# Row-table fills on the sync engine, register loads as steps of their own, three-operand normalisation, new step orders

### What does this kernel compute?

```python
x = L0_attn_x                                        # (8, 256, 128)
x = _layernorm(x + attention(x))                     # rotary, 16 heads, 4 KV heads of 64
x = _layernorm(x + xd @ wd.T + bias)                 # x and weight rounded to a 6-bit grid, blocks of 32
x = _layernorm(x + local + global_)                  # 8 local heads in segments of 64, 4 heads over segment means
logits = tokens @ Wr + br; expert = argmax(logits)   # 8 experts, one per token
h = relu(tokens @ W1[expert] + b1[expert])
x = _layernorm(x + (h @ W2[expert] + b2[expert]) * max_prob)
```

### What was edited?

The eight fills of the table move from ScalarE's list to the sync engine's, behind the fetch of batch 1. The register loads of expert numbers leave the `z_up` steps and become steps `z_e`, with the wait for the table. The normalisations and the conversion of `slot` are written as `scalar_tensor_tensor`. All eight step lists are reordered (the four of the turn are shown, and part of what the TensorE tail has that is new).

```diff
 PE_ORDER = """
-    Q.5' w.0' Peven.1' O.0' S.3' Podd.1' w.1' f_xdT.0'' Q.6' w.2' f_F.0'' Peven.2' Q.7' S.4' Podd.2' O.1' X.0 w.3'
-    w.4' t_x2T.0'' Peven.3' S.5' Podd.3' t_QK.0'' w.5' w.6' K.0 Peven.4' O.2' t_V.0'' S.6' Podd.4' O.3' w.7'
-    t_SL.1'' t_SL.0'' O.4' Peven.5' t_Gp.0'' S.7' t_SG.0'' Podd.5' w.8' w.9' t_PL.0'' O.5' t_OL.0'' Peven.6' K.1
-    t_oLT.0'' Podd.6' t_Y3.0'' Peven.7' Q.0 O.6' Q.1 t_x3T.0'' Podd.7' S.0 O.7' t_LG.0'' V.0 Q.2 f_Wo.0' f_Wo.1' S.1
-    Q.3 t_pos.0'' Peven.0 Q.4 S.2 Podd.0
+    Q.4' S.2' Podd.0' w.0' Q.5' w.1' Peven.1' O.0' S.3' Podd.1' f_xdT.0'' Q.6' f_F.0'' w.2' w.3' Peven.2' Q.7' S.4'
+    Podd.2' w.4' w.5' O.1' Peven.3' t_x2T.0'' X.0 S.5' Podd.3' t_QK.0'' w.6' w.7' Peven.4' O.2' t_V.0'' S.6' Podd.4'
+    O.3' w.8' t_SL.1'' t_SL.0'' O.4' Peven.5' t_Gp.0'' S.7' t_SG.0'' Podd.5' K.0 t_PL.0'' O.5' t_OL.0'' Peven.6' K.1
+    t_oLT.0'' Podd.6' t_Y3.0'' Peven.7' Q.0 O.6' Q.1 Podd.7' t_x3T.0'' S.0 O.7' w.9' t_LG.0'' V.0 Q.2 f_Wo.0'
+    f_Wo.1' S.1 t_pos.0'' Q.3 Peven.0
 """
 PE_TAIL = """
...
+    Peven.7' O.6' Podd.7' t_pos.0'' O.7' f_Wo.0' f_Wo.1' z_e.0' z_e.1' z_e.2' z_e.3' z_T.0' z_T.1' z_up.0' z_T.2'
+    z_hT.0' z_e.4' z_up.1' z_T.3' f_xdT.0' z_e.5' z_up.2' f_F.0' z_T.4' z_hT.1' z_e.6' z_up.3' z_down.0' t_x2T.0'
+    z_e.7' z_up.4' t_QK.0' z_T.5' z_down.1' t_V.0' t_SL.1' t_SL.0' z_hT.2' t_Gp.0' z_e.8' z_up.5' t_SG.0' z_hT.3'
...
 """
 ACT_ORDER = """
-    Vsb.0' exp.2' exp.3' PTeven.0' PTodd.0' exp.4' exp.5' w.0' oT.0' PTeven.1' PTodd.1' f_xdTsb.0'' exp.6' exp.7'
-    w.1' w.2' PTeven.2' PTodd.2' exp.8' exp.9' t_x2Tsb.0'' xT.0 w.3' PTeven.3' oT.1' w.10' w.4' PTodd.3' t_qL.0''
-    exp.10' exp.11' PTeven.4' oT.2' w.5' PTodd.4' w.11' oT.3' exp.12' exp.13' t_expL.1'' oT.4' t_expL.0'' w.6'
-    PTeven.5' w.12' w.7' PTodd.5' t_expG.0'' t_pLT.0'' t_pLT1.0'' exp.14' exp.15' w.8' PTeven.6' oT.5' t_oLTsb.0''
-    t_oGT.0'' w.13' PTodd.6' PTeven.7' kd.0 PTodd.7' oT.6' t_x3Tsb.0'' oT.7' t_lexp.0'' w.9' empty.0' exp.0 exp.1
+    exp.3' Vsb.0' PTeven.0' PTodd.0' exp.4' exp.5' w.0' w.1' PTeven.1' PTodd.1' f_xdTsb.0'' exp.6' exp.7' PTeven.2'
+    oT.0' w.2' w.3' w.10' PTodd.2' exp.8' exp.9' oT.1' PTeven.3' xT.0 w.4' w.5' t_x2Tsb.0'' PTodd.3' exp.10'
+    t_qL.0'' exp.11' PTeven.4' w.11' oT.2' w.6' w.12' w.7' PTodd.4' oT.3' w.8' exp.12' exp.13' t_expL.1'' t_expL.0''
+    oT.4' PTeven.5' PTodd.5' t_expG.0'' t_pLT.0'' t_pLT1.0'' exp.14' exp.15' PTeven.6' t_oLTsb.0'' t_oGT.0'' oT.5'
+    w.13' PTodd.6' PTeven.7' kd.0 oT.6' t_x3Tsb.0'' PTodd.7' oT.7' w.9' exp.0 exp.1 t_lexp.0'' exp.2
 """
 DVE_ORDER = """
-    qrt.7' max.8' max.9' f_norm.1'' t_means.0'' rsums.4' xTlo.0 max.10' max.11' w.0' rsums.5' krt.0 t_kL.0'' w.1'
-    max.12' t_vL.0'' max.13' t_sL.1'' t_sL.0'' t_G.0'' w.2' t_sG.0'' rsums.6' max.14' max.15' w.3' t_softG.0''
-    t_oL.0'' rsums.7' krt.1 t_stats.2'' qrt.0 w.4' w.5' w.6' t_norm.2'' qrt.1 max.0 max.1 t_route.0'' t_route.1''
-    w.7' rsums.0 w.8' w.9' qrt.2 f_stats.0' max.2 max.3 qrt.3 f_norm.0' f_quant.0' rsums.1 qrt.4 max.4 max.5
-    f_quant.1' f_quant.2' rsums.2 qrt.5 max.6 max.7 qrt.6 f_stats.1' rsums.3 t_slot.0''
+    rsums.3' f_norm.1'' max.8' qrt.7' max.9' rsums.4' xTlo.0 t_means.0'' max.10' max.11' t_kL.0'' w.0' max.12'
+    rsums.5' max.13' w.1' w.2' t_vL.0'' t_sL.1'' rsums.6' t_sL.0'' t_G.0'' max.14' t_sG.0'' max.15' krt.0 w.3'
+    t_softG.0'' t_oL.0'' rsums.7' krt.1 w.4' w.5' t_stats.2'' qrt.0 t_norm.2'' qrt.1 max.0 max.1 w.6' w.7' w.8'
+    t_route.0'' t_route.1'' w.9' qrt.2 rsums.0 f_stats.0' max.2 max.3 qrt.3 f_norm.0' f_quant.0' rsums.1 qrt.4 max.4
+    max.5 f_quant.1' f_quant.2' rsums.2 qrt.5 max.6 max.7 qrt.6 f_stats.1' t_slot.0''
 """
 POOL_ORDER = """
-    norm.4' qrope.6' qrope.7' norm.5' norm.6' f_norm.1'' w.0' f_res.0' norm.7' krope.0 t_stats.2'' qrope.0 brows.0''
-    qrope.1 norm.0 f_stats.0' qrope.2 qrope.3 f_norm.0' f_z.0' norm.1 qrope.4 f_xd.0' norm.2 qrope.5 f_stats.1'
-    norm.3 t_scatter.0''
+    w.0' norm.6' f_res.0' norm.7' krope.0 t_stats.2'' qrope.0 qrope.1 norm.0 qrope.2 f_stats.0' f_norm.0' f_z.0'
+    norm.1 qrope.3 qrope.4 f_xd.0' norm.2 qrope.5 f_stats.1' norm.3 norm.4 qrope.6 f_norm.1' brows.0'' qrope.7
+    t_scatter.0'' norm.5
 """
@@ -618,6 +619,10 @@
                 sp.dma_start(x_res[:], x[bass.ds(b, 1)].rearrange("a (t p) d -> p (a t) d", p=P)).then_inc(xres_ready, 16)
 
             fetch(1, 0)
+            sp.wait_ge(rows_zeroed, 10)
+            for e in range(E):
+                sp.dma_start(rows_by_expert[e * REGION:(e + 1) * REGION, :].rearrange("(a p) r -> p a r", p=P),
+                             empty[:].unsqueeze(1).to_broadcast([P, REGION // P, ROW])).then_inc(emptied, 16)
             fetch_residual(1, 0)
             fetch(2, 1)
             with sp.Fori(2, B - 1) as i:
@@ -1020,6 +1025,10 @@
                     mm(T1[:, 0:TT * E], ones_r[:], flat(0, TT), start=False, stop=True)
                     mm(T1[:, TT * E:3 * E], ones_r[:], flat(1, 2), start=True, stop=False)
                     mm(T1[:, TT * E:3 * E], ones_r[:], flat(2, 3), start=False, stop=True).then_inc(posp_ready, 1)
+                if kind == "z_e":
+                    pe.wait_ge(table, TABLE)
+                    for j in (2 * c, 2 * c + 1):
+                        zexpert[j] = pe.value_load(ztab[0:1, j:j + 1], min_val=0, max_val=E - 1)
                 if kind == "z_T":
                     pe.wait_ge(xblk_ready[c], 32)
                     if c == 0:
@@ -1036,13 +1045,12 @@
                         pe.wait_ge(w1_hi_ready, 4)
                         pe.wait_ge(w1_lo_ready, 4)
                         pe.wait_ge(exp_ready, B * HEADS * TT)
-                        pe.wait_ge(table, TABLE)
                     if c >= 2:
                         pe.wait_ge(zh_ready, c - 1)
                     pe.wait_ge(zhi_ready, c + 1)
                     pe.wait_ge(zlo_ready, c + 1)
                     for q in range(2):
-                        e = zexpert[2 * c + q] = pe.value_load(ztab[0:1, 2 * c + q:2 * c + q + 1], min_val=0, max_val=E - 1)
+                        e = zexpert[2 * c + q]
                         of = lambda w: w[:, bass.ds(e, 1), :].rearrange("p a n -> p (a n)")
                         at, o = slice(q * P, (q + 1) * P), pS[:, c % 2, q * HID:(q + 1) * HID]
                         mm(o, first_rows[:], of(b1_rows), start=True, stop=False)
@@ -1253,11 +1261,6 @@
 
                     act.wait_ge(route, n(b, RSTEPS, 3))
                     s.activation(lexp[:], lsub[:], ACT.Exp).then_inc(lexp_ready, 1)
-                if kind == "empty" and first(b):
-                    act.wait_ge(rows_zeroed, 10)
-                    for e in range(E):
-                        s.dma_start(rows_by_expert[e * REGION:(e + 1) * REGION, :].rearrange("(a p) r -> p a r", p=P),
-                                    empty[:].unsqueeze(1).to_broadcast([P, REGION // P, ROW])).then_inc(emptied, 16)
                 if kind == "z_hi":
                     act.wait_ge(zTp_ready, c + 1)
                     if c == 0:
@@ -1427,8 +1430,8 @@
                     else:
                         dve.wait_ge(scattered, n(b, TT * 16, 0))
                 for t in range(TT):
-                    v.tensor_scalar(dst[:, t, 0:D], y[i][:, t, :], mean[i][:, t:t + 1], rstd[i][:, t:t + 1], ALU.subtract,
-                                    ALU.mult).then_inc(xa_ready[i], 1)
+                    v.scalar_tensor_tensor(dst[:, t, 0:D], y[i][:, t, :], mean[i][:, t:t + 1],
+                                           rstd[i][:, t:t + 1].to_broadcast([P, D]), ALU.subtract, ALU.mult).then_inc(xa_ready[i], 1)
 
             def step(b, kind, c):
                 T0, T1 = pT[0], pT[1]
@@ -1610,7 +1613,7 @@
                     dve.wait_ge(row_ready, n(b, 1, 1))
                     if not first(b):
                         dve.wait_ge(scattered, n(b, TT * 16, 0))
-                    v.tensor_copy(slot[:], row_no[:]).then_inc(slot_ready, 1)
+                    v.scalar_tensor_tensor(slot[:], row_no[:], 1.0, row_no[:], ALU.mult, ALU.max).then_inc(slot_ready, 1)
                 if kind == "z_table":
                     count = [0]
 
@@ -1674,8 +1677,8 @@
                     dve.wait_ge(zmean_ready, c + 1)
                     dve.wait_ge(zrstd_ready, c + 1)
                     for q in range(2):
-                        v.tensor_scalar(xblk[2 * c + q][:, 0:D], zy[:, c % 2, q, :], zmean[:, q:q + 1], zrstd[:, q:q + 1],
-                                        ALU.subtract, ALU.mult).then_inc(zfin_ready, 1)
+                        v.scalar_tensor_tensor(xblk[2 * c + q][:, 0:D], zy[:, c % 2, q, :], zmean[:, q:q + 1],
+                                               zrstd[:, q:q + 1].to_broadcast([P, D]), ALU.subtract, ALU.mult).then_inc(zfin_ready, 1)
             sweep(dve, DVE_ORDER, DVE_TAIL, step)
 
 
```

(59 more changed lines are left out.)

### What did one profiled run look like?

How to read it: one execution, slowest core, us unless ns; L and a number is a source line. 1 busy time by engine, 2 the same in 40 slices (tenths; PEclk the granted TensorE clock), 3 DMA queues, 4 the chain that set the end, 5 groups by cost and what they waited for, 6 DMA issues and landing times.

```text
span 585.0 us, 11886 instructions
## 1 busy us (share of the span) xinstructions
PE 474.0 (81%) x3563; PEld 353.7 (60%) x3563; DVE 390.8 (67%) x1123; ACT 303.7 (52%) x913; POOL 273.8 (47%) x276
## 2 busy tenths in 40 slices
PE   1897802898888997998799879988998887488895
PEld 1664602666755775677567756766675555257784
DVE  2457503877596769767876787687858965567554
ACT  3377501677356745774566557745665662134241
POOL 2355301646365536455535564457345632203466
PEclk9999965899898999999999999998999997599998
DMA  6500299000000000000000000000000000210000
GB/s 191 183 2 2 74 275 224 1 2 19 2 2 9 21 2 0 9 18 1 9 0 18 0 9 0 18 0 9 0 11 1 11 1 14 60 39 7 22 26 23
DMA packets 31279, 19.24 MB, mean 33 GB/s; under 512 B 3093, under 2 KB 29758, under 8 KB 31244
## 3 DMA queue, kind: packets, MB, share of 16 engines
q10 hardware_dynamic: 15488, 8.11, 6.0%
q1 hardware_dynamic: 14604, 8.83, 5.4%
q0 software_dynamic: 1152, 1.87, 1.0%
HBM read 8.67 MB, written 10.63 MB: 33 GB/s over the span
## 4 chain that ended last, share of the span: by engine, by line
issue 28%; DVE 24%; PE 21%; POOL 14%; ACT 5%; ACTq 4%; DMA 1%; DVEq 1%; SPq 0%; POOLq 0%
POOL probs L710 5%; PE pS L867 5%; DVE negmax L1465 5%; ACTq L1259 4%; ACT probs L1190 3%; PE pF L910 3%; PE pP L881 3%; DVE qrt L1457 3%; POOL out L748 2%; PE pO L895 2%; DVE xa L1430 2%; POOL xb L685 2%; POOL krope L699 1%; POOL rstd L678 1%; POOL zrstd L744 1%
## 5 line engine op out<-in xcount | busy, mean ns | idle before, releaser
L710 POOL TENSOR_TENSOR probs<-probs,rsums 128x1024 f32<-128x1024 f32 x64 | 121.1, 1893 | 150.9 <-DVE rsums L1472 148.5
L1190 ACT ACTIVATE probs<-pS,negmax 128x256 f32<-128x256 f32 x256 | 117.4, 471 | 79.0 <-DVE negmax L1465 53.5
L1198 ACT ACTIVATE probsT<-pP 128x512 f32<-128x512 f32 x128 | 76.9, 601 | 81.6 <-PE pP L881 79.8
L867 PE MATMUL pS<-kd,qrope 64*128 64x256 f32 x512 | 78.5, 428 | 25.9 <-ACT probs L1190 25.6
L1465 DVE TENSOR_REDUCE negmax<-pS 128x2 f32<-128x512 f32 x128 | 82.7, 683 | 19.3 <-PE pS L867 19.1
L881 PE MATMUL pP<-cst,probs 128*128 128x128 f32 x512 | 83.8, 288 | 7.4 <-POOL probs L710 3.7
L881 PEld LDWEIGHTS pP<-cst,probs 128*128 128x128 f32 x512 | 56.6, 144 | 31.9 <-issue 27.0
L895 PE MATMUL pO<-probsT,V 128*64 128x256 f32 x512 | 72.6, 406 | 0.8 <-ACT oT L1204 0.6
L867 PEld LDWEIGHTS pS<-kd,qrope 64*128 64x128 f32 x512 | 46.9, 197 | 42.6 <-ACT probs L1190 29.9
L705 POOL TENSOR_TENSOR qrope<-qrt 128x256 f32<-128x256 f32 x64 | 47.3, 744 | 19.4 <-DVE qrt L1457 17.7
L796 PE MATMUL pQ<-xT_hi,wq_hi 128*128 128x256 f32 x128 | 43.0, 336 | 13.3 <-DVE qrt L1457 12.5
(11 more groups left out here) (281 smaller groups left out, 951.3 us busy)
## 6 DMA issues: line engine op xcount, KB each, us to landing
rows_by_expert<-empty ACTq DMA_DIRECT2D x8, 990.0 KB, 11.3
x_in<-in_L_attn_x SPq DMA_DIRECT2D x8, 128.0 KB, 2.2
w<-in_L_ffn_W SPq DMA_DIRECT2D x1, 1024.0 KB
x_res<-in_L_attn_x SPq DMA_DIRECT2D x8, 128.0 KB, 2.1
probs<-rows_by_expert SPq DMA_DIRECT2D x15, 66.0 KB, 1.9
wq<-in_L_attn_Wq SPq DMA_DIRECT2D x1, 512.0 KB, 6.5
wo<-in_L_attn_Wo SPq DMA_DIRECT2D x1, 512.0 KB
kd<-rows_by_expert SPq DMA_DIRECT2D x7, 66.0 KB, 1.8
```

Source lines behind the costliest of these rows:

```text
L710: g.tensor_tensor(probs[:, c % 2], probs[:, c % 2], rsums[:, c % 2, :].unsqueeze(2).to_broadcast([P, 2 * TT, N]), ALU.mult).then_inc(probs ...
L867: last = mm(pS[:, h, t * N:(t + 1) * N], qrope[rows, c % 2, t * P:(t + 1) * P], kd[rows, kv, :], start=True, stop=True)
L1190: s.activation(probs[:, pair % 2, k, :], pS[:, h, t * N:(t + 1) * N], ACT.Exp, bias=negmax[:, pair % 2, k:k + 1], accum_out=psums[:, pair ...
L1198: s.activation(probsT[:, c % 2, h, :], pP[:], ACT.Copy).then_inc((pTeven_ready, pTodd_ready)[h], 1)
```

### What were the times without the change?

| | before |
|---|---|
| median of 3 runs | 585.82 us (581.40 to 586.93) |
| profiled execution: its time, its span | 587.34 us, 585.0 us |
| PE busy | 474.0 us (81%) |
| DVE busy | 390.8 us (67%) |
| ACT busy | 303.7 us (52%) |
| POOL busy | 273.8 us (47%) |

### What happened to the run time?

The kernel now needs 4.3% less time.

The changed kernel takes 559.94 us (557.54 to 560.19, 4 runs) against 584.85 us (581.40 to 586.93, 4 runs) before: the ratio is 0.957, 95% interval 0.952 to 0.963. The profiled execution took 557.54 us, with a span of 555.3 us.

A forecast was written before the change was run, and what follows sets the result against it. TensorE was taken to bound most of the kernel, but not the stretch where the change acts hardest. Sum: 585.8 - 24 (stall) - 3 (clock) - 4.5 (instruction forms) = 554 us, range 541 to 567.

The forecast's parts named there:

- The stall of ScalarE's queue: Turn 1, ScalarE's eight row-table transfers: sending them from the sync engine takes off 24 of the 25.16 us.
- TensorE's lower clock behind them: Behind the stall, granted clock 0.52 for 13.5 us with 9.05 us of matmul: about 3 us taken back.
- 4.5 us for the three-operand instructions: VectorE's slot conversion and xrow normalisation: 9.3 and 8.6 us off VectorE, about a quarter, 4.5 us, counted as time.
- Nothing for the new step orders: Step lists and register loads: counted as nothing, since they move work within queues that stay in order.
- The way to the slower side: New order: eight turns each losing 4.1 us to a late buffer or result give 587 us; slower by over 1%: 0.03.
- The other danger: The 8 MB of fills beside the first batch's compute may delay other transfers: a smaller loss, called possible.

### Why was the prediction right in the main and missed in two steps?

The forecast was 554 us, from 541 to 567, and faster; measured were 559.94 us against 584.85.

**The stall of ScalarE's queue: right in its mechanism, some 3 us too large.** The forecast took 24 us for the 25.16 us in which ScalarE sent eight fills ahead of its exponentials, and 3 us for TensorE's lower clock behind them. This is the main cause of the outcome. The fills moved alone took the kernel from 585.96 to 562.06 us, by 23.9, and put back into the changed kernel they raised it from 559.94 to 582.99 us (one run). Between the profiled executions the first two turns shorten by 27.7 us with the fills alone, and that this is near the 27 forecast is luck: 3.2 us of it lie in a first stretch (70.7 to 67.5 us) that ends before TensorE stalls, and that stretch is as short (67.7 us) in the changed kernel with the fills back on ScalarE. The stretch with the stall shortened by 24.5 us. The forecast sized the stall by ScalarE's queue, but TensorE, which had an output projection left to run when the queue stopped, waited 22.06 us; that this makes the difference was read from the trace and not tried. The fills still take 25.33 us to send, but from a queue on which no computation waited.

The Trainium skill, page "DMA: Bandwidth & Descriptors", section "Issuing engines are not separate DMA queues", says that issuing from several engines saves only the sequencer's time, which it calls usually small relative to the DMA. Here it was not small: a fill landed 11.3 us after its issue (median), sending all eight held ScalarE for 25.16 us, about 3.1 us each, and moving them gained nearly that time.

**4.5 us for the three-operand instructions: wrong.** The forecast read the 1504 ns of a two-element conversion, rightly, as a wait, but took it that the new form would not wait, in the conversion and in the normalisation of xrow: 9.3 + 8.6 us off VectorE, a quarter of it as time. (The 8.6 adds up means of instructions that overlap: 16 times 882 ns is 14.1 us, where their busy time was 10.8.) VectorE's busy time rose, from 390.8 to 394.2 us. With the old forms back in the changed kernel the time was 560.11 us, the same, and the old copy took 169 ns; with the old step lists the new form took 1499 ns on average. In these traces such an instruction waits, in either form, when it starts during GpSimd's 1.9 us product (scaling of the probabilities) or its 0.7 us rotary addition, or 0.04 us ahead of them. The lists decide whether they do: the new ones freed the conversion and caught the second xa normalisation of each turn instead, 2.25 us for two halves where 0.6 is its length alone. Against a memset of GpSimd the form does matter: 1.03 us against 3.41 us for a pair, once in the kernel with the old step lists, and not in the changed one, whose memsets stand elsewhere.

The Trainium skill, page "SBUF — State Buffer", section "Who interferes with whom", has this rule: a VectorE instruction with two inputs in SBUF contends with a GpSimd instruction that reads SBUF and not with one that only writes, while copy, cast and tensor_scalar can run in two-port modes that contend with GpSimd in general. The traces agree on these points: 1499 ns on average for the new slot form where it meets GpSimd's product, 169 ns for the copy that misses it and 1504 ns on average where it meets it, 1.03 against 3.41 us beside the memset. Not every reading instruction of GpSimd holds VectorE, though: in the tail of the kernel before, a tensor_scalar that started while GpSimd raised variances to a power (two elements a row, 0.64 us still to run) took 0.35 us, its usual time.

**Nothing for the new step orders: wrong, in two directions that nearly cancel.** The forecast said that they move work within queues that stay in order. The new turn lists cost 8.5 us: with the old turn lists alone the changed kernel took 551.48 us. (The new form's 2.4 us beside the memsets, which only the old lists have there, are a part of it.) What costs is one pair of steps: VectorE's reciprocal, which releases GpSimd's product, stands directly ahead of the xa normalisation. Exchanging the two gave 542.11 us, 17.8 us less, with turns of 55.1 us against 57.4 in the changed kernel and 56.3 in the kernel before (54.5, 56.3 and 55.5 for turns at granted clock 1.00 throughout). So the rest of the new turn lists is worth about 1 us a turn, and the collision covered it; which steps of the rest give it was not tried. The new tail saves 6.9 us in the traces, where the forecast had nothing. The register loads are not why: put back between the matmuls they left the time at 559.10 us and the tail at 88.0 us, against 86.6 after and 93.5 before. A wait of 6.0 us of TensorE for one input is gone from the tail; both kernels with the old tail have it (6.0 and 5.9 us, and a tail of 93.5 us each), and none with the new one. That this wait alone was the saving was read from the traces and not tried.

**The way to the slower side** that the forecast named, turns that lose time to a result that comes late, took place at a smaller size: 1.2 us a turn in place of 4.1. The other danger, fills that delay transfers beside the first batch, did not show: with the fills beside it (DMA share 0.81) the stretch up to the first output projection took 67.9 us, and 67.7 with the fills back on ScalarE behind it.

In sum, the gain was 24.9 us where 31.5 was forecast. The fills gave 23.9 in place of 27, and all the rest together 1.0 in place of 4.5: the forms gave nothing, the tail saved 6.9 us (in the traces) and the turns lost 8.5 (between medians; a part of that is the form's 2.4). That these two, both counted as nothing, nearly cancel is luck.

### What carries over to other kernels?

Sending eight fills of 990 KB each held the sending queue for 25 us, from ScalarE and from the sync engine alike: such transfers belong on an engine that computes nothing. A short VectorE instruction with a long mean was a wait here: look in the timeline for the GpSimd instruction that was running, and change the moment before the form. When step lists are rearranged, look at each step that releases GpSimd work and at the one right behind it on VectorE; one exchanged pair was worth 17.8 us here, more than two thirds of the 24.9 us that the whole change gave.

### What did the hardware show that was not expected?

- A three-operand instruction on two elements a row waits for the end of GpSimd's 1.9 us product just as one on 128 does: it took about 1.7 us (median) with the old step lists, against 0.16 alone, and the one on 128 took 1.98 against 0.35.
- The same form beside a GpSimd memset did not wait (1.03 us a pair), and a tensor_scalar did (3.41 us).
- A VectorE hold of 1.65 us cost 1.8 us of the turn where the granted clock stayed at 1.00, and 2.9 us where it fell to 0.66 in the five microseconds behind. In the five microseconds ahead TensorE was as busy in both cases (2.90 and 2.89 us).
- The first of the eight fills in the kernel before took ScalarE 0.44 us to send, each later one 3.4 to 3.6 us, and they landed 3.3 to 4.1 us apart: the sending went at the pace of the transfers. No run varied their size or number.
